# Row sums of a graph mask in a four-layer GNN kernel: folded slot by slot to 13 bf16 blocks and added inside TensorE's triangular products

## The chip, the cores and the metric

One core of one Trainium2 chip runs the whole program in one launch. The metric is the device time of one execution in microseconds (us), taken as the median of several runs. Names used below: TensorE (PE in the rows, its weight loads PEld), VectorE (DVE), ScalarE (ACT), GpSimd (POOL), and SyncE (SP), whose queue (SPq) issues the large loads.

## The reference, cut to what matters

Four graph layers share one 3327 x 3327 adjacency matrix `adj` (about 0.5 % of its entries are not zero). Each layer is followed by a residual sum and a layer norm.

```python
# layer 0: Chebyshev, K = 3: three products with adj
T_curr = L_tilde @ x ; out = x @ w[0] + T_curr @ w[1]
for k in range(2, K + 1):
    T_next = 2.0 * (L_tilde @ T_curr) - T_prev ; out = out + T_next @ w[k] ; ...
# layer 1: one product with adj, and its row sums
u_comm = Wt @ XB - jnp.sum(Wt, axis=1, keepdims=True) * XB
# layer 2: weights that decay with the rank of a neighbour from the end of its row
mask = (adj != 0) ; rank = jnp.cumsum(mask, axis=1) ; deg = rank[:, -1:]
k = jnp.minimum(deg, 100.) ; pos = rank - (deg - k)
w = mask * jnp.where(pos > 0, 0.5 ** (k - pos), 0.0) ; out = w @ (input @ weight) + bias
# layer 3: hyperbolic aggregation with adj / deg
```

Layer 2 needs, for each entry that is not zero, how many come after it in its row. The change touches the first step of that count.

## The kernel before, in words

The matrix is padded to 26 x 26 blocks of 128. A **slot** is 128 output rows with all 3328 columns, laid out so that its 26 blocks of 128 columns lie one behind another on 128 partitions (1664 KB). SBUF holds 13 slots, half the matrix, so each half is loaded anew in turn by `load_rows` on SP's queue. The 13 slots form four **chunks**, `CHUNKS = [(10, 3), (3, 4), (7, 3), (0, 3)]`: three "narrow" ones of 3 slots and one "wide" one of 4. Eight chunks, n = 0 to 7, make one product of the matrix with a 64-wide operand. Layer 0 takes three such passes (n = 0 to 7, 8 to 15, 16 to 23), layer 1 a fourth (n = 24 to 31). In each pass one half is still resident and the other is loaded while the first is worked on; pass 0 has to load both.

On TensorE, `product` runs 26 fp32 products for a chunk, 13 steps `h` of two. Between steps it does other work (`between`): at h = 4 `back` turns the product of the chunk before back to rows, which waits for ScalarE's copy of it (`to_sbuf`, L933); at h = 6 `counts_after` (L655 to L661).

On VectorE, iteration n of one loop (L1325 to L1348) does for chunk n: the first two pairs of `count_codes`, then `back_1`, `back_2` or `back_3` for chunk n-1 (the next operand; `back_3` holds a layer norm), then the row sums of chunk n (n up to 7, `count_rows` and `fold_rows`), then `base_codes`, then the other pairs of `count_codes`.

The count of layer 2 has three steps.

1. Row sums, `count_rows`: for a whole chunk, blocks 0 and 1 are turned into a mask in PSUM (fp32, L1267), then 12 instructions add the mask of two more blocks each (L1270); `fold_rows` brings the two columns of blocks together as bf16 in SBUF (L1280, L1282). VectorE does it for each of the 8 chunks: 15 instructions, 128x768 wide for a narrow chunk and 128x1024 for the wide one.
2. `counts_after`: one TensorE product with a strictly triangular 128 x 128 matrix (`tri_sb`) adds these sums over the partitions behind each one; `base_codes` (L1290) cuts the result at 100 and stores it as bytes; ScalarE sends it to DRAM (`store_base`).
3. `count_codes`: 26 running counts for each of the 8 jobs, two to a **pair** (L1320), 104 pairs in all. ScalarE turns each pair into codes (L952) and sends them to DRAM (L955). `PAIRS_IN` says how many pairs belong to iteration n, `JOB_ORDER` in which order the jobs come. A job's slots must stay until its counts are done, so SP waits for `v_rdy` (VectorE's counter of running counts) before it loads over them: for chunk 3 of the second half of pass 1 until 52, of the second half of pass 2 until 156.

What orders the work is written by hand: the program order on each engine and the semaphores between them. Only the lines of the row sums, of `counts_after` and the table `PAIRS_IN` are touched.

Of the kernel before, what the change touches and what calls it, by code (L numbers as in the profile page):

```python
# [38 lines left out]
P = 128  # L39
# [34 lines left out]
PAIRS_IN = {9: 6, 10: 7, 11: 7, 12: 7, 13: 9, 14: 6, 15: 6, 16: 5, 17: 7, 18: 5, 19: 5, 20: 5, 21: 8, 22: 6, 23: 5, 24: 4, 25: 3, 26: 3}  # L74
LATE_PAIRS = sum(count for at, count in PAIRS_IN.items() if at < 23)
ROW_STEPS = PAIRS + 2
# [74 lines left out]
def gnn_kernel(nc, a_blocks, xt, x_nat, wx, early, consts, few, late, tri, out):  # L151
    with ExitStack() as ctx:
# [84 lines left out]
        row_sums = [words(at, 256).bitcast(BF16) for at in (late_codes, late_codes + 256, late_codes + 512, own + 1088)]  # L237
        assert 256 * (STAGES - LATE_STAGES) <= NCONST
# [13 lines left out]
        def base_of(job):  # L252

            c = job % NC
            if job < NC:
                return wide_base[:, :] if c == WIDE else words(own + 1344 + 96 * NARROW.index(c), 96).bitcast(U8)
            return (late_base[:, :], counts[1][:, 0:4 * P], counts[2][:, 0:3 * P], late_base[:, :])[c]

        assert 1344 + 3 * 96 <= REGION

        def row_acc(n):

            return banks[:, 4:6, :].rearrange("p b w -> p (b w)")[:, 0:CHUNKS[n % NC][1] * 2 * P]

# [85 lines left out]
        rs = sem("row_sums_ready")  # L350
        after = sem("counts_after_done")
# [68 lines left out]
        def _(sp):  # L420
# [19 lines left out]
            for c in range(NC):  # L440
                sp.wait_ge(prod, c + 1)
                sp.wait_ge(rs, ROW_STEPS * (c + 1))
                load_rows(c, 0)
            for c in range(NC):
                sp.wait_ge(prod, 2 * NC + c + 1)
                if c < 2:
                    sp.wait_ge(rs, ROW_STEPS * (NC + c + 1))
# [161 lines left out]
        def _(pe):  # L609
# [57 lines left out]
            for k in range(2):  # L667
                for c in range(NC):
# [6 lines left out]
                    if n >= 2:  # L675
                        between[6] = lambda n=n: counts_after(n - 2)
                    product(n, c, CHUNKS[c], k * HB + CUM[c], blocks(X0), first_half + second_half, {}, between)

            for p, src, order in ((1, T1, second_half + first_half), (2, X0, first_half + second_half)):
                for k in range(2):  # L680
                    for c in range(NC):
# [3 lines left out]
                        if n < 2 * NC + 2:  # L685
                            between[6] = lambda n=n: counts_after(n - 2)
# [236 lines left out]
        def _(act):  # L923
# [34 lines left out]
            for n in range(6 * NC):  # L958
# [6 lines left out]
                if 3 <= n <= JOBS:  # L965
                    store_base(n - 3)
                if n == JOBS:
                    store_base(n - 2)
                if n == JOBS + 1:
                    store_base(n - 2)  # L970
# [156 lines left out]
        def _(dve):  # L1127
# [128 lines left out]
            def count_rows(n, steps):  # L1256

                c = n % NC
                s0, cnt = CHUNKS[c]
                acc = row_acc(n).rearrange("p (s w) -> p s w", s=cnt)  # L1260
                for k in steps:
                    a = a_flat[:, s0:s0 + cnt, 2 * k * P:(2 * k + 2) * P]
                    if k == 0:
                        dve.wait_ge(arrived, n // NC * HB + CUM[c])
                        if n:
                            dve.wait_ge(rs, n * ROW_STEPS)
                        dve.tensor_scalar(acc, a, 0.0, None, ALU.not_equal).then_inc(rs, 1)  # L1267
                    else:
                        dve.wait_ge(rs, n * ROW_STEPS + k)
                        dve.scalar_tensor_tensor(acc, a, 0.0, acc, ALU.not_equal, ALU.add).then_inc(rs, 1)  # L1270

            def fold_rows(n):

                cnt = CHUNKS[n % NC][1]
                acc = row_acc(n).rearrange("p (s u w) -> p s u w", s=cnt, u=2)
                sums = split(row_sums[n % 4], cnt)
                dve.wait_ge(rs, n * ROW_STEPS + PAIRS)
# [565 lines left out]
```

## Time and profile before

| what | us |
|---|---|
| median of 3 runs (782.83 to 784.52) | 782.87 |
| the profiled execution, its own time | 784.85 |
| its span, first to last instruction | 783.0 |
| PE busy / DVE busy / ACT busy / POOL busy in the span | 646.7 / 613.8 / 336.8 / 148.1 |

The profiled execution is 1.98 us above the median, and its span leaves 1.85 us outside the first and the last instruction. Busy shares are means over stages that have different limits, so they are read by stage: pass 0 lies at 23 to 138 us, pass 1 up to 235, pass 2 up to 326, pass 3 up to 433; layers 2 and 3 follow.

### The profile page before, as it was taken

What the parts mean: (1) busy time and instruction counts of PE and PEld (TensorE: products, weight loads), DVE (VectorE), ACT (ScalarE), POOL (GpSimd) and SP (SyncE); (2) the same over time, 40 slices, a digit from 0 to 9 for tenths busy, and PEclk for the clock granted to TensorE, in tenths of its full rate; (3) what the DMA queues carried; (4) which work ended last, traced back from release to release, by engine and by line L of the source; (5) the groups of instructions that cost most, each with busy time, mean ns of one, the idle gap of its engine ahead of it and who ended that gap; (6) DMA issues with size and microseconds to landing.
All of it is one profiled execution on the core that took longest, in us unless ns stands there. A gap on an engine that the chain in (4) does not pass through costs nothing.

```text
span 783.0 us, 9941 instructions
## 1 busy us (share of the span) xinstructions
PE 646.7 (83%) x3456; PEld 272.9 (35%) x3456; DVE 613.8 (78%) x1268; ACT 336.8 (43%) x380; POOL 148.1 (19%) x130
## 2 busy tenths in 40 slices
PE   5589597889989997899999677773599999998770
PEld 5234233334434443345444322322422233232230
DVE  0749999988887888769636787896687888889867
ACT  0100000036666555456434677660365555555352
POOL 0000000000000000000000000000088888776640
PEclk9979888999989999899999899996799999999995
DMA  8999991199945997352999994000005577554001
GB/s 308 404 404 403 405 405 53 30 360 407 407 179 195 410 409 283 125 220 103 371 403 408 409 409 173 1 1 5 1 0 209 185 305 291 190 218 175 0 1 46
DMA packets 67952, 182.29 MB, mean 233 GB/s; under 512 B 4539, under 2 KB 18811, under 8 KB 67835
## 3 DMA queue, kind: packets, MB, share of 16 engines
q1 hardware_dynamic: 51772, 170.12, 56.0%
q10 hardware_dynamic: 16128, 11.51, 4.5%
q8 instruction: 29, 0.48, 0.2%
q14 instruction: 23, 0.19, 0.1%
HBM read 169.26 MB, written 12.35 MB: 232 GB/s over the span
## 4 chain that ended last, share of the span: by engine, by line
PE 39%; DVE 36%; DMA 10%; issue 6%; ACT 6%; ACTq 1%; POOL 1%; SPq 0%; DVEq 0%; POOLq 0%
DVE banks L1270 11%; PE banks L632 11%; PE banks L800 9%; DMA slots<-a_blocks 7%; PE banks L842 5%; DVE slots L1372 4%; DVE work L1320 4%; PE banks L843 4%; PE banks L757 2%; PE banks L764 2%; ACT work L952 2%; ACT cst L952 2%; DMA codes<-work 2%; DVE slots L1637 1%; PE banks L615 1%
## 5 line engine op out<-in xcount | busy, mean ns | idle before, releaser
L632 PE MATMUL banks<-slots,work 128*64 128x384 f32 (+1 forms) x1664 | 319.8, 537 | 33.7 <-POOLq L580 22.7
L603 POOL TENSOR_TENSOR slots<-slots 128x512 f32<-128x512 f32 (+1 forms) x126 | 147.9, 1201 | 609.3 <-DVE slots L1637 609.1
L632 PEld LDWEIGHTS banks<-slots,work 128*64 128x64 f32 x1664 | 119.5, 142 | 201.5 <-issue 171.3
L1320 DVE SCALAR_TENSOR_TENSOR work<-slots,work 128x384 uint8<-128x384 f32 (+1 forms) x205 | 121.0, 590 | 23.3 <-ACT cst L952 5.9
L1071 ACT ACTIVATE slots<-banks,cols 128x1024 f32<-128x1024 f32 (+1 forms) x91 | 95.5, 1052 | 88.7 <-PE banks L843 71.8
L1270 DVE SCALAR_TENSOR_TENSOR banks<-slots,banks 128x768 f32<-128x768 f32 (+1 forms) x96 | 98.7, 1028 | 3.3
L800 PE MATMUL banks<-slots,work 128*64 128x512 f32 (+1 forms) x364 | 93.2, 592 | 1.4 <-POOL slots L603 1.4
L933 ACT COPY work<-banks 128x384 f32<-128x384 f32 (+1 forms) x32 | 16.2, 505 | 145.1 <-PE banks L632 138.7
L952 ACT ACTIVATE work<-work,cols 128x768 uint8<-128x768 uint8 (+1 forms) x60 | 60.1, 1002 | 42.7 <-DVE work L1320 28.4
L989 ACT ACTIVATE slots<-slots,cols 128x1152 uint16<-128x1152 uint8 x54 | 64.8, 1247 | 27.2 <-PE banks L764 27.2
L1637 DVE SCALAR_TENSOR_TENSOR slots<-slots,banks 128x1024 f32<-128x1024 f32 (+1 forms) x63 | 71.3, 1139 | 6.3 <-ACT slots L1071 5.5
L842 PE MATMUL banks<-slots 128*128 128x512 bf16 (+1 forms) x182 | 66.8, 371 | 7.0 <-DVE slots L1643 3.9
L757 PE MATMUL banks<-slots,work 128*128 128x416 bf16 x208 | 46.6, 349 | 26.4 <-DVE slots L1372 26.3
L843 PE MATMUL banks<-slots 80*128 80x512 bf16 (+1 forms) x182 | 66.2, 367 | 0.0
L1372 DVE TENSOR_TENSOR slots<-slots 128x1664 bf16<-128x1664 bf16 x52 | 53.0, 1020 | 0.3
L952 ACT ACTIVATE cst<-work,cols 128x768 uint8<-128x768 uint8 (+1 forms) x44 | 42.6, 968 | 15.0 <-ACT cst L952 7.3
L842 PEld LDWEIGHTS banks<-slots 128*128 128x128 bf16 x182 | 17.7, 97 | 85.3 <-issue 25.3
L1637 DVE SCALAR_TENSOR_TENSOR banks<-slots,banks 128x1024 f32<-128x1024 f32 (+1 forms) x28 | 32.3, 1153 | 12.2 <-ACT slots L1071 10.5
L1643 DVE TENSOR_TENSOR slots<-banks,slots 128x512 f32<-128x512 f32 (+1 forms) x56 | 34.0, 649 | 3.3 <-DVE banks L1637 0.5
L757 PEld LDWEIGHTS banks<-slots,work 128*128 128x128 bf16 x208 | 16.5, 99 | 54.5 <-DVE slots L1372 36.4
L1358 DVE TENSOR_SCALAR slots<-slots 128x512 uint16<-128x512 uint8 x54 | 22.6, 424 | 11.4 <-PE banks L764 10.6
L800 PEld LDWEIGHTS banks<-slots,work 128*64 128x64 f32 x364 | 18.4, 136 | 32.5 <-issue 22.9
(182 smaller groups left out, 512.2 us busy)
## 6 DMA issues: line engine op xcount, KB each, us to landing
slots<-a_blocks SPq DMA_DIRECT2D x73, 1664.0 KB, 19.9
slots<-a_blocks SPq DMA_DIRECT2D x4, 6656.0 KB, 19.7
slots<-codes SPq DMA_DIRECT2D x6, 672.0 KB, 15.2
codes<-work ACTq DMA_DIRECT2D x41, 96.0 KB, 5.5
slots<-codes SPq DMA_DIRECT2D x6, 624.0 KB, 11.3
codes<-cst ACTq DMA_DIRECT2D x37, 96.0 KB, 6.3
slots<-a_blocks SPq DMA_DIRECT2D x1, 3328.0 KB, 12.0
codes<-work ACTq DMA_DIRECT2D x19, 128.0 KB, 1.7
```

Of the source, the lines that this page charges most:

```text
L603: pool.tensor_tensor(s, s, a6(t % 2, 2 * h + u, cnt), ALU.mult).then_inc(mul_p, 1)
L632: last = pe.matmul(banks[side * D:(side + 1) * D, c % 2, 0:cnt * P], operand[:, order[at], :], a_slot[:, s0:s0 + cnt, order[at], :], start ...
L757: pe.matmul(banks[:, bank, 0:QUARTER], split_of(NB - t)[:, 0, 0:2 * D], wt[(half * CODES + t - 1) % WEIGHT_RING][:, n * QUARTER:(n + 1) * ...
L800: return pe.matmul(banks[side * D:(side + 1) * D, bank, 0:cnt * P], nf[:, jb, :], s[:, 0:cnt * P], start=(jb < 2), stop=(jb >= NB - 2))
L842: pe.matmul(o, ua[:, jb * P:(jb + 1) * P], chunk_of(va, t, w), start=True, stop=False)
L843: last = pe.matmul(o, ub[:, jb * P:(jb + 1) * P], chunk_of(vb, t, w), start=False, stop=True)
L952: act.activation(stage[to][:, 0:2 * w], counts[pair % 3][:, 0:2 * w], ACT.Relu, bias=cols[:, 3:4], scale=-1.0).then_inc(cv, 1)
L1071: act.activation(sq[q % 2][:, :, 0:w], form_pair(q, w), ACT.Square, bias=cols[:, 10:11]).then_inc(q_done, 1)
L1270: dve.scalar_tensor_tensor(acc, a, 0.0, acc, ALU.not_equal, ALU.add).then_inc(rs, 1)
L1320: dve.scalar_tensor_tensor(split(counts[pair % 3][:, u * w:(u + 1) * w], cnt), a_slot[:, s0:s0 + cnt, NB - 1 - (2 * i + u), :], 0.0, split ...
L1372: dve.tensor_tensor(w, w, wt[u % WEIGHT_RING], ALU.subtract).then_inc(w_rdy, 1)
L1637: dve.scalar_tensor_tensor(f if by_vector else s[:, :, 0:w], sq[q % 2][:, :, 0:w], FAR, f, ALU.add, ALU.mult)\
```

## The change

The row sums are no longer made for a chunk in PSUM. For each slot, VectorE makes two instructions of 128x1664: the first writes the mask of blocks 0 to 12 as bf16 into one of two SBUF tiles (`masks`, one of them in the room of `cst`, the other in `work`), the second adds the mask of blocks 13 to 25. TensorE then adds the 13 blocks itself: 13 triangular products of 128 columns for each slot, into one PSUM region. The counts of a slot can start when that slot has landed. A new semaphore `rs_used` holds VectorE back until the slot two before has been added. In each chunk all slots but the last are added ahead of the chunk's product, and the last one at h = 6; before, the counts of chunk n-2 were made at h = 6 of chunk n. `base_codes(n - 1)` now follows the row sums of chunk n, one chunk sooner; `store_base` too, and the running counts begin at n = 8 instead of 9.

```diff
-PAIRS_IN = {9: 6, 10: 7, 11: 7, 12: 7, 13: 9, 14: 6, 15: 6, 16: 5, 17: 7, 18: 5, 19: 5, 20: 5, 21: 8, 22: 6, 23: 5, 24: 4, 25: 3, 26: 3}
+PAIRS_IN = {8: 5, 9: 7, 10: 7, 11: 7, 12: 6, 13: 8, 14: 6, 15: 5, 16: 5, 17: 7, 18: 5, 19: 5, 20: 5, 21: 7, 22: 6, 23: 5, 24: 4, 25: 2, 26: 2}
...
-            def counts_after(n):
+            def counts_after(n, slots_in):
 
-                c = n % NC
-                pe.wait_ge(rs, ROW_STEPS * (n + 1))
+                k, c = divmod(n, NC)
                 pe.wait_ge(b8, n - 1) if n >= 2 else pe.wait_ge(xw_sb, len(XW_GROUPS))
-                w = CHUNKS[c][1] * P
-                pe.matmul(banks[:, 6 + n % 2, 0:w], tri_sb[:, 0, :], row_sums[n % 4][:, 0:w], start=True, stop=True)\
-                    .then_inc(after, 1)
+                for i in slots_in:
+                    nth = k * HB + CUM[c] - CHUNKS[c][1] + i
+                    pe.wait_ge(rs, 2 * nth + 2)
+                    for b in range(HB):
+                        last = pe.matmul(banks[:, 6 + n % 2, i * P:(i + 1) * P], tri_sb[:, 0, :], masks[nth % 2][:, b * P:(b + 1) * P],
+                                         start=(b == 0), stop=(b == HB - 1))
+                    last.then_inc(rs_used, 1)
...
-                    if n >= 2:
-                        between[6] = lambda n=n: counts_after(n - 2)
+                    counts_after(n, range(CHUNKS[c][1] - 1))
+                    between[6] = lambda n=n, c=c: counts_after(n, [CHUNKS[c][1] - 1])
                     product(n, c, CHUNKS[c], k * HB + CUM[c], blocks(X0), first_half + second_half, {}, between)
...
+                for i in range(cnt):
+                    nth = k * HB + CUM[c] - cnt + i
+                    dve.wait_ge(arrived, nth + 1)
+                    if nth >= 2:
+                        dve.wait_ge(rs_used, nth - 1)
+                    mask = masks[nth % 2]
+                    dve.tensor_scalar(mask, a_flat[:, s0 + i, 0:HB * P], 0.0, None, ALU.not_equal).then_inc(rs, 1)
+                    dve.wait_ge(rs, 2 * nth + 1)
+                    dve.scalar_tensor_tensor(mask, a_flat[:, s0 + i, HB * P:NB * P], 0.0, mask, ALU.not_equal, ALU.add).then_inc(rs, 1)
...
             for n in range(6 * NC + 1):
-                if n == 0:
-                    count_rows(0, range(PAIRS))
-                    fold_rows(0)
+                if n < 2 * NC:
+                    count_rows(n)
+                if 1 <= n <= 2 * NC:
+                    base_codes(n - 1)
                 count_codes(n, slice(0, 2))
                 if n:
                     (back_1, back_2, back_3)[(n - 1) // (2 * NC)]((n - 1) % (2 * NC))
...
-                if 2 <= n < 2 * NC + 2:
-                    base_codes(n - 2)
                 count_codes(n, slice(2, None))
```

How this moves the instructions is shown at two places. First VectorE in pass 0, the iteration of one narrow chunk: before, n = 3.

```order
L1227 COPY work<-banks 128x192
L1229 TENSOR_TENSOR work<-banks,work 128x192
L1267 TENSOR_SCALAR banks<-slots 128x768
L1270 SCALAR_TENSOR_TENSOR banks<-slots,banks 128x768 x12
L1280 CAST work<-banks 128x384
L1282 TENSOR_TENSOR work<-banks,work 128x384
L1290 TENSOR_SCALAR wide_base<-banks 128x512
```

and now, n = 3 (line numbers are those of the changed file; L1258 and L1260 are the two instructions of a slot, L1268 is `base_codes`, L1219 and L1221 are `back_1`):

```order
L1258 TENSOR_SCALAR work<-slots 128x1664
L1260 SCALAR_TENSOR_TENSOR work<-slots,work 128x1664
L1258 TENSOR_SCALAR cst<-slots 128x1664
L1260 SCALAR_TENSOR_TENSOR cst<-slots,cst 128x1664
L1258 TENSOR_SCALAR work<-slots 128x1664
L1260 SCALAR_TENSOR_TENSOR work<-slots,work 128x1664
L1268 TENSOR_SCALAR work<-banks 128x384
L1219 COPY work<-banks 128x192
L1221 TENSOR_TENSOR work<-banks,work 128x192
```

Fifteen instructions of the chunk became six, and `back_1` moved behind the row sums.

Second TensorE in pass 0, around a product of a narrow chunk: before (L632 is `product`, L642 `back`, L660 `counts_after`).

```order
L632 MATMUL banks<-slots,work 64x384 x22
L642 MATMUL banks<-work 128x128 x3
L632 MATMUL banks<-slots,work 64x384 x4
L660 MATMUL banks<-work,tri_sb 128x512
L632 MATMUL banks<-slots,work 64x384 x22
```

and now (L627 is `product`, L637 `back`, L657 `counts_after`):

```order
L657 MATMUL banks<-cst,tri_sb 128x128 x13
L657 MATMUL banks<-work,tri_sb 128x128 x13
L627 MATMUL banks<-slots,work 64x384 x8
L637 MATMUL banks<-work 128x128 x3
L627 MATMUL banks<-slots,work 64x384 x4
L657 MATMUL banks<-cst,tri_sb 128x128 x13
L627 MATMUL banks<-slots,work 64x384 x14
```

One wide triangular product per chunk became 39 of 128 columns (52 for the wide chunk), two thirds of them ahead of the product.

## Rows read from the trace of the kernel before

**Rows 1.** The page: granted TensorE clock and GB/s in 40 slices of 19.6 us.
```profile
PEclk9979888999989999899999899996799999999995
GB/s 308 404 404 403 405 405 53 30 360 407 407 179 195 410 409 283 125 220 103 371 403 408 409 409 173 1 1 5 1 0 209 185 305 291 190 218 175 0 1 46
```
**Rows 2.** Timeline of PE, passes 0 to 3: start, us, what, count, [idle before <-releaser].
```profile
23.57 10.33 PE L632 MATMUL banks<-slots,work 128*64 128x384 f32 x52 [3.45 <-issue]
...
131.55 0.59 PE L660 MATMUL banks<-work,tri_sb 128*128 128x512 bf16 x1 [4.49 <-DVE work L1290]
...
180.88 0.94 PE L642 MATMUL banks<-work 128*128 128x128 f32 x6
...
190.43 0.94 PE L642 MATMUL banks<-work 128*128 128x128 f32 x6
...
222.84 5.38 PE L632 MATMUL banks<-slots,work 128*64 128x384 f32 x16 [3.73 <-POOLq L580]
...
316.88 4.65 PE L632 MATMUL banks<-slots,work 128*64 128x384 f32 x16 [7.58 <-POOLq L580]
...
338.76 3.23 PE L632 MATMUL banks<-slots,work 128*64 128x384 f32 x16
...
393.37 1.94 PE L632 MATMUL banks<-slots,work 128*64 128x512 f32 x8 [1.73 <-POOLq L580]
```
**Rows 3.** Timeline of DVE, 98 to 113 us: one narrow chunk's row sums.
```profile
98.13 0.95 DVE L1267 TENSOR_SCALAR banks<-slots 128x768 f32<-128x768 f32 x1
...
113.12 1.22 DVE L1267 TENSOR_SCALAR banks<-slots 128x1024 f32<-128x1024 f32 x1
```
**Rows 4.** Timeline of DVE: where the running counts start, and pass 2.
```profile
162.56 2.41 DVE L1320 SCALAR_TENSOR_TENSOR work<-slots,work 128x384 uint8<-128x384 f32 x4
...
272.98 0.35 DVE L1248 TENSOR_TENSOR work<-banks,work 128x192 f32<-128x192 f32 x1
...
277.38 6.17 DVE L1320 SCALAR_TENSOR_TENSOR work<-slots,work 128x384 uint8<-128x384 f32 x10 [0.21 <-DVE work L1215]
...
298.35 9.97 DVE L1320 SCALAR_TENSOR_TENSOR work<-slots,work 128x384 uint8<-128x384 f32 x16 [0.21 <-DVE work L1215]
...
327.60 3.73 DVE L1320 SCALAR_TENSOR_TENSOR work<-slots,work 128x512 uint8<-128x512 f32 x5
...
338.20 0.36 DVE L1212 TENSOR_TENSOR work<-work,small 128x189 f32<-128x189 f32 x1
```
**Rows 5.** Timeline of SP's queue: the loads issued.
```profile
153.37 2.34 SPq L438 DMA_DIRECT2D slots<-a_blocks  x3
...
244.76 1.48 SPq L438 DMA_DIRECT2D slots<-a_blocks  x3
...
256.76 7.71 SPq L438 DMA_DIRECT2D slots<-a_blocks  x4
...
299.57 1.48 SPq L438 DMA_DIRECT2D slots<-a_blocks  x3
```
**Rows 6.** Timeline of DVE, 549 to 554 us: 1664-wide instructions in SBUF.
```profile
549.51 1.03 DVE L1655 CAST slots<-work 128x1664 bf16<-128x1664 f32 x1 [1.03 <-issue]
...
551.58 1.89 DVE L1658 TENSOR_TENSOR slots<-work,slots 128x1664 bf16<-128x1664 f32 x1
```
**Rows 7.** Timeline of PE, 128-column bf16 products, each with its own weight load.
```profile
555.67 1.95 PE L874 MATMUL banks<-tri_sb,slots 128*128 128x128 bf16 x16 [0.26 <-ACT slots L1082]
...
560.89 1.18 PE L874 MATMUL banks<-tri_sb,slots 128*128 128x128 bf16 x18 [0.63 <-ACT slots L1082]
```
**Rows 8.** The two stretches of rows 7 by windows; the column before the last two is the granted clock.
```profile
560.90:562.00 1.10, 1.10 (x18) 1.01 (x18) 0.34 (x1) 0.59 (x2) 0.00 (x0) 1.00 0.00 0
553.50:557.80 4.30, 3.84 (x32) 3.17 (x32) 3.96 (x24) 2.99 (x4) 0.00 (x0) 0.50 0.00 0
```
**Rows 9.** Timeline of ACT: the first copies, and one coding of a narrow pair.
```profile
20.16 1.73 ACT L927 COPY work<-banks 128x448 f32<-128x448 f32 x4 [18.13 <-PE banks L615]
...
203.20 0.94 ACT L952 ACTIVATE work<-work,cols 128x768 uint8<-128x768 uint8 x1 [0.46 <-ACT work L952]
```

More of the change, by code:

```diff
@@ L236, in gnn_kernel @@
                 [cst[:, 256 * n:256 * (n + 1)].bitcast(U8) for n in range(STAGES - LATE_STAGES)]
-        row_sums = [words(at, 256).bitcast(BF16) for at in (late_codes, late_codes + 256, late_codes + 512, own + 1088)]
-        assert 256 * (STAGES - LATE_STAGES) <= NCONST
+        HALF_ROW = HB * P // 2
+        masks = [ap.bitcast(BF16) for ap in (cst[:, 0:HALF_ROW], words(own + 576, HALF_ROW))]
+        assert max(256 * (STAGES - LATE_STAGES), HALF_ROW) <= NCONST and 576 + HALF_ROW == 1408
         def stage_of(pair):
@@ L255, in base_of @@
             if job < NC:
-                return wide_base[:, :] if c == WIDE else words(own + 1344 + 96 * NARROW.index(c), 96).bitcast(U8)
+                return wide_base[:, :] if c == WIDE else words(own + (0, 96, 1408)[NARROW.index(c)], 96).bitcast(U8)
             return (late_base[:, :], counts[1][:, 0:4 * P], counts[2][:, 0:3 * P], late_base[:, :])[c]
-        assert 1344 + 3 * 96 <= REGION
-        def row_acc(n):
-            return banks[:, 4:6, :].rearrange("p b w -> p (b w)")[:, 0:CHUNKS[n % NC][1] * 2 * P]
+        assert 2 * 96 <= 3 * D and 1408 + 96 <= REGION
         code_at = [10 * SLOT, 8 * SLOT]
@@ L349, in gnn_kernel @@
         spl_rdy = sem("split_ready")
-        rs = sem("row_sums_ready")
-        after = sem("counts_after_done")
+        rs = sem("slot_masks_ready")
+        rs_used = sem("slot_masks_summed")
         b8 = sem("base_codes_ready")
@@ L964, in _ @@
                 to_sbuf(n, c, CHUNKS[c])
[L965 to L970, printed above, removed]
+                if 1 <= n <= JOBS:
+                    store_base(n - 1)
                 store_codes(n, slice(3, None))
@@ L1253, in back_3, with count_rows @@
                 dve.sem_inc(xf_rdy, 1)
[L1256 to L1258 removed]
+            def count_rows(n):
+                k, c = divmod(n, NC)
                 s0, cnt = CHUNKS[c]
[L1260 to L1277, printed above, removed]
[L1278 to L1282 removed]
+                for i in range(cnt):
[7 more added lines that the diff above has]
+                    dve.scalar_tensor_tensor(mask, a_flat[:, s0 + i, HB * P:NB * P], 0.0, mask, ALU.not_equal, ALU.add).then_inc(rs, 1)
             def base_codes(n):
                 w = CHUNKS[n % NC][1] * P
[L1287 removed]
+                dve.wait_ge(rs_used, n // NC * HB + CUM[n % NC])
                 if n == JOBS - 1:
@@ L1376, in _ @@
                 s0, cnt = CHUNKS[c]
+                if m == 0:
+                    for at in NARROW:
+                        dve.wait_ge(b8_st[at], 16)
                 x2 = rows(X2, k, s0, cnt)
```

21 lines of the change are left out of this document (2 added, 19 removed).

## The prediction

> **What bounds the kernel now.** I read the page's slices first [rows 1]. DMA moves 400 GB/s and more from 20 to 117 us, then 53 and 30: pass 0 is loaded at full rate, its two halves are in by about 120, and then nothing loads for 35 us. So whatever ends pass 0 after 120 us isn't DMA. The timeline of TensorE says what it is [rows 2]. A narrow chunk takes 9.55 us (180.88 to 190.43), which splits into 8.6 of `product` and 0.95 of `back`. In chunk 7 TensorE stops for 4.49 us ahead of the triangular product, for VectorE, which is behind with the row sums. In chunks 8 and 9 it stops again. One narrow chunk costs VectorE 14.99 us (98.13 to 113.12) [rows 3], against TensorE's 9.55. Pass 0 is bound by DMA, and from 100 us on by VectorE.
>
> VectorE's delay goes on. The running counts can only start at 162.56 [rows 4]. From there to 320 us VectorE hardly rests, and loads wait for its count. The load for chunk 23 needs count 156, so it goes out at 299.57 [rows 5], in the VectorE row that starts at 298.35 [rows 4], and TensorE stops 7.58 us until 316.88 [rows 2]: 17.3 us from issue to start. Chunk 15 stops for 3.73 in the same way. At 338.76 TensorE goes on in chunk 24 just after VectorE has written the last operand of pass 3 (338.20 + 0.36). From there to 433 TensorE is the bound, but for 1.73 us ahead of chunk 29, whose load waits until all 208 counts are done. **So the quantity to follow is the start of the running counts, and then VectorE's chain to 338.56.**
>
> **VectorE's cost of a slot.** Two 1664-wide instructions take the place of a chunk's fifteen. The second has two inputs, one of them fp32, as a 1664-wide TENSOR_TENSOR has: 1.89 us [rows 6]. The first has one input in SBUF and bf16 out, as the CAST of 1.03 us [rows 6]. If this comparison ran at the two-input rate it would be 1.89; I take 1.03, since input and output types and places are the same. With 0.07 for two semaphores a slot is 2.99 us, a narrow iteration 3 x 2.99 + 0.55 (`base_codes`) + 0.7 (`back_1`) = 10.2 in place of 14.99.
>
> **TensorE's cost of a slot.** 13 products of 128 columns. The nearest rows are bf16 of that width, each with its own weight load: 18 in 1.18 us, of which about 0.25 is the end of the last one, so 0.055 apart; at the other level 16 in 1.95, so 0.11 apart [rows 7]. The windows show a granted clock of 1.00 and 0.50 there, 2.4 and 1.2 GHz [rows 8]. With 0.1 us for coming in and out of another kind of product, a slot costs 13 x 0.057 + 0.1 = 0.85 us at full clock, 1.53 at half. Between I take 0.85 and a tenth of the difference: in pass 0 the clock was 0.8 to 0.9 [rows 1] with TensorE waiting 20 us, and now it waits less. A narrow chunk becomes 9.55 + 2.55 = 12.1 us, a wide one (12.0 between the two loads that answer to the ends of chunks 16 and 17 [rows 5]) becomes 15.4.
>
> The Trainium skill, "TensorE: Matmul & The Clock Gate", section "Back-to-back issue gap", gives about 81 ns for pairs of weight load and 128-column product, where rows 7 show 55 at full clock. By it a slot would be 1.15 us.
>
> **Pass 0, step by step.** VectorE can begin when ScalarE's first copies end, 20.16 + 1.73 = 21.9 [rows 9]. Slots land every 4.2 us (1664 KB at 404 GB/s), so the first two are there: masks at 24.9 and 27.9. Their sums, cold, end at 29.3, and only now does `product` 0 start; before it was 23.57 [rows 2]. It ends at 29.3 + 10.3 + 0.9 = 40.5. For a wide chunk three slots are summed first, and with two masks the third can be made only when the first is summed: 40.5 + 0.85 + 3.0 + 0.85 = 45.2. Chunk 1 ends at 58.1, and the others follow at 12.1 each (12.3 behind the wide one, whose `back` is longer): products start at 59.8, 72.1, 84.2. Chunk 5 pays the wide stall of 3.0 again: 99.3, ends 112.2; chunk 6 starts at 113.9, chunk 7 at 126.2. The last slot lands at about 122, so DMA no longer stops TensorE from chunk 2 on; VectorE, 10.3 us after the start of a product, is ready with the second mask of the next chunk just as TensorE asks for it. The last sum is done 5.75 us into chunk 7: **the running counts start at 132.0, not 162.6.** Chunk 9 ends at 158.2 (before: 153.4 for chunk 8 [rows 5] + 4.2 + 12.0 = 169.6).
>
> **The chain of running counts.** In iterations 8 to 10 VectorE waits for TensorE's `back` (5, 3.5 and 1 us). From there it goes by ScalarE, which needs 0.94 + 0.46 = 1.40 for a narrow pair [rows 9] and about 1.6 for a wide one. With the new table 26 pairs are done at 180; 17 more narrow and 13 wide ones with five `back_2` of 0.7 come to 48, so iteration 16 ends at 228. TensorE, at 9.55 and 12.0 a chunk from 158.2, is there at the same time, and the load for chunk 15 is no longer late. In pass 2 an iteration is 4.4 (`back_3`, 272.98 to 277.38) + 6.1 (five pairs) [rows 4]. Iteration 17 with its 7 pairs and three more end at 275, which is pair 78, since the new table has it in iteration 20. So chunk 23 starts at 275.1 + 17.3 = 292.4 in place of 316.9. That is 24.5 us, but not the end. To the last operand of pass 3 VectorE still has four `back_3`, 13 narrow and 7 wide pairs (1.5 each, 3.73 us for five counts [rows 4]): 44.8 us, to 319.9, where before it was 338.56. Chunk 24 waits there some 6 us: **18.7 us are left of 24.5.** From then on all is as before, except that iterations 25 and 26 have a pair less each, so that the load for chunk 29 is 1.5 us less late: 20.2. The tenth of half clock takes back 0.068 x 23 slots = 1.5. Moved `base_codes` and `store_base` cost nothing in themselves: they are the same instructions, covered by VectorE's slack of a few us in iterations 8 to 10. Gain: 18.7 us. Against the profiled execution 784.85 - 18.7 = 766.2; it stood 1.98 above the median, so the median becomes **764**.
>
> **Rivals.**
> - *VectorE's comparison runs at the two-input rate* (1.89 in place of 1.03). Then VectorE paces pass 0: 12.85 for a narrow chunk in place of 12.1, 0.86 more in each wide stall and 1.7 at the start, 8 us in all: 772. For it: the instruction before, of the same kind but into PSUM, was at the full 0.95 us for 768 [rows 3]. Against: that writes PSUM, this doesn't.
> - *The triangular products are slower.* At half clock all through, 0.68 x 23 = 15.6 more than at full: 778.5. At 81 ns, 0.3 x 23 = 7 more: 770, which is the skill's rule named above. For it: the half clock shows up after every longer wait.
> - *Slower than before.* Each product waits for its own weight load and the clock stays at half: 0.11 + 0.11 a product, 2.96 us a slot, 2.1 x 23 = 48 us more. TensorE then bounds pass 0 alone, and the time is 783 - 20 + 48, about 811. It decides from 0.85 + 20/23 = 1.72 us a slot on, 125 ns a product. Against: rows 7 have weight loads and products overlapping, at either level.
> - *More than forecast.* TensorE keeps up with DMA (chunk 7 at 122, not 126) or VectorE loses less in iterations 8 to 11: 4 to 8 us more, 756 to 760.
> - *No change*: the earlier start is lost again at chunk 24, if VectorE there lags by 20 instead of 6 us.
>
> **How the numbers follow.** Forecast 0.55 (758 to 770), slower products 0.15, comparison at the two-input rate 0.10, more than forecast 0.08, no change 0.05, slower 0.07. The range leaves out the slower case, no change and the edges: 754 to 779. 0.3 %, 2.3 us, is about what a measurement of this kernel can tell from no change. Faster 0.88, same 0.05, slower 0.07.
>
> **What would show it.** The comparison at 1.0 us and the addition at 1.9. Thirteen triangular products in 0.75 to 0.85 us. The first `product` near 29, later than before. The first running count near 132. A load issue near 275 where 299.57 was, no stop ahead of chunk 15, under 1 us ahead of chunk 23, and a new stop in chunk 24 that VectorE ends. I am wrong if TensorE in pass 0 waits for masks in every narrow chunk, or if the running counts start early and chunk 24 isn't earlier.

## The result, and the profile after

| what | before | with the change |
|---|---|---|
| median of 4 runs, us | 782.85 (782.31 to 784.52) | 775.54 (772.93 to 777.64) |
| the profiled execution, its own time and its span, us | 784.85, 783.0 | 775.92, 774.1 |
| PE, DVE, ACT busy, us | 646.7, 613.8, 336.8 | 660.1, 573.5, 336.8 |

The ratio is 0.9906, with a 95% interval from 0.9882 to 0.993: faster by 7.3 us, 0.9%, which is small but clear of the spread. The forecast was 18.7 us. The sign was right and the range held the time, but more than half of the forecast gain is missing, so the question is where 11.4 us went.

The page of the changed kernel, granted clock and GB/s in 40 slices of 19.35 us, for [rows 1]:

```profile
PEclk9999999999989999899999899996699999999995
GB/s 299 403 404 404 405 405 97 109 409 407 408 95 267 409 404 270 74 275 104 407 403 407 411 353 144 1 0 6 1 0 219 182 306 288 187 231 178 0 1 47
```

The eights of pass 0 have become nines. The gap between the passes is now two slices at 97 and 109 GB/s (before 53 and 30), and behind it stand three at 407 to 409: from 155 to 213 us DMA rests nowhere.

**Pass 0**, timeline of VectorE with the first two slots:

```profile
22.63 1.03 DVE L1258 TENSOR_SCALAR cst<-slots 128x1664 bf16<-128x1664 f32 x1 [1.52 <-ACT work L923]
23.69 1.89 DVE L1260 SCALAR_TENSOR_TENSOR cst<-slots,cst 128x1664 bf16<-128x1664 f32 x1
25.50 1.02 DVE L1258 TENSOR_SCALAR work<-slots 128x1664 bf16<-128x1664 f32 x1
```

A slot costs 2.87 us from start to start (22.63 to 25.50). TensorE at the beginning, at the wide chunk 5 and in chunk 7 (L627 is `product`, L637 `back`, L657 the triangular products), for [rows 2]:

```profile
25.73 1.55 PE L657 MATMUL banks<-cst,tri_sb 128*128 128x128 bf16 x13 [4.97 <-DVE cst L1260]
28.50 1.57 PE L657 MATMUL banks<-work,tri_sb 128*128 128x128 bf16 x13 [1.23 <-DVE work L1260]
30.00 6.24 PE L627 MATMUL banks<-slots,work 128*64 128x384 f32 x24
36.17 0.90 PE L657 MATMUL banks<-cst,tri_sb 128*128 128x128 bf16 x13
...
45.69 0.90 PE L657 MATMUL banks<-work,tri_sb 128*128 128x128 bf16 x13 [2.39 <-DVE work L1260]
...
100.35 0.90 PE L657 MATMUL banks<-cst,tri_sb 128*128 128x128 bf16 x13 [2.40 <-DVE cst L1260]
101.19 3.65 PE L627 MATMUL banks<-slots,work 128*64 128x512 f32 x16
...
128.37 2.80 PE L627 MATMUL banks<-slots,work 128*64 128x384 f32 x16
...
133.41 0.90 PE L657 MATMUL banks<-work,tri_sb 128*128 128x128 bf16 x13
```

The stop of 4.49 us in chunk 7 is gone. What is left are the first slots and one stop of 2.4 us in each wide chunk. The next two views are VectorE from the start of the running counts to the last operand of pass 3 (for [rows 4]) and SP's loads (for [rows 5]):

```profile
134.82 2.39 DVE L1298 SCALAR_TENSOR_TENSOR work<-slots,work 128x384 uint8<-128x384 f32 x4
142.45 0.36 DVE L1219 COPY work<-banks 128x192 f32<-128x192 f32 x1 [5.24 <-PE banks L637]
...
149.84 1.15 DVE L1298 SCALAR_TENSOR_TENSOR work<-slots,work 128x384 uint8<-128x384 f32 x2 [1.94 <-ACT cst L948]
...
162.04 1.15 DVE L1298 SCALAR_TENSOR_TENSOR work<-slots,work 128x384 uint8<-128x384 f32 x2 [3.89 <-ACT work L948]
...
222.76 0.36 DVE L1228 SCALAR_TENSOR_TENSOR work<-banks,work 128x192 f32<-128x192 f32 x1 [4.49 <-PE banks L637]
...
328.97 0.36 DVE L1204 TENSOR_TENSOR work<-work,small 128x189 f32<-128x189 f32 x1
```

```profile
148.41 91.33 SPq L433 DMA_DIRECT2D slots<-a_blocks  x16
...
285.16 1.60 SPq L433 DMA_DIRECT2D slots<-a_blocks  x3
...
333.31 2.80 SPq L433 DMA_DIRECT2D slots<-a_blocks  x3
```

The counts start at 134.8 instead of 162.6. But chunk 8, whose end releases the first load over a slot of pass 0, ends at 148.4 instead of 153.4: **28 us on one chain, 5 on the other.** TensorE from chunk 15 to chunk 24, for [rows 2]:

```profile
205.16 6.03 PE L627 MATMUL banks<-slots,work 128*64 128x384 f32 x36
216.21 5.39 PE L627 MATMUL banks<-slots,work 128*64 128x384 f32 x16 [5.02 <-POOLq L575]
...
303.61 2.80 PE L627 MATMUL banks<-slots,work 128*64 128x384 f32 x16 [0.75 <-POOLq L575]
308.44 0.88 PE L637 MATMUL banks<-work 128*128 128x64 f32 x6 [2.03 <-ACT work L929]
...
321.23 1.54 PE L637 MATMUL banks<-work 128*128 128x64 f32 x6 [3.37 <-ACT work L929]
322.70 6.02 PE L627 MATMUL banks<-slots,work 128*64 128x384 f32 x20
...
331.75 3.23 PE L627 MATMUL banks<-slots,work 128*64 128x384 f32 x16
```

Chunk 15, which the prediction had on time, waits 5.02 us for its slots, longer than the 3.73 of before. And behind the wait come 16 products in 5.39 us, where 128.37 shows 16 in 2.80. The windows show the granted clock of these two stretches (the column before the last two):

```profile
116.10:118.70 2.60, 2.60 (x17) 1.01 (x16) 2.56 (x3) 0.00 (x0) 0.00 (x0) 1.00 1.03 404
216.30:221.50 5.20, 5.20 (x16) 1.60 (x16) 1.83 (x3) 3.82 (x4) 0.00 (x0) 0.50 0.26 88
```

So this stop costs 5.0 us of waiting and 2.6 us at 1.2 GHz behind it. (The kernel before paid the same 2.6 behind its stop: 5.38 us for 16 products at 222.84 in [rows 2].) VectorE gets it too: the `back` of chunk 14 is issued at h = 4 of chunk 15, so at 222.76 VectorE has waited 4.49 us for it, and its counts from there on to the last operand at 329.33 start that much later.

There is a second such place, ahead of chunk 24. TensorE waits 3.37 us for ScalarE's copy of a product, which stands behind three pairs of codes, and then takes 1.54 us for the 6 products of `back` (0.88 at 308.44) and 6.02 us for 20 products that take 3.45 us in the kernel before. The granted clock there is 0.50 to 0.56. This half clock costs 3.2 us, and TensorE goes on in chunk 24 at 331.75, 2.4 us after VectorE's last operand; in the kernel before it was 0.2 us (338.76 after 338.56). The new stop in chunk 24 that VectorE was to end did not come.

What DMA did ahead of chunk 15, 150 to 216 us (q1 holds the loads, q10 the stores that ScalarE issues; packets, MB, share of 16 engines, then issues with KB each):

```profile
DMA packets 12730, 26.25 MB, mean 398 GB/s; under 512 B 988, under 2 KB 6087, under 8 KB 12725
...
q1 hardware_dynamic: 6846, 22.09, 83.3%
q10 hardware_dynamic: 5879, 4.09, 18.7%
...
codes<-cst ACTq DMA_DIRECT2D x18, 96.0 KB, 6.3
codes<-work ACTq DMA_DIRECT2D x18, 96.0 KB, 6.2
```

From chunk 8's end to chunk 15's start, 148.41 to 216.21, DMA carries the 13 slots of the second half (22.1 MB) and the codes of some 40 pairs, and those take 18.7% of 66 us, 12.3 us. The prediction counted no stores.

### The profile page after: what moved, and what is told of

Its sections match the earlier page's. It is cut to its first block, busy times and chain, and to the rows that moved or that the text cites. A ratio compares the mean times of both kernels' runs of the same rounds, so it can differ in the third digit from the quotient of the medians.

```text
span 774.1 us, 10542 instructions
## 1 busy us (share of the span) xinstructions
PE 660.1 (85%) x3772; PEld 290.6 (38%) x3786; DVE 573.5 (74%) x1200; ACT 336.8 (44%) x380; POOL 148.0 (19%) x130
## 4 chain that ended last, share of the span: by engine, by line
PE 58%; DVE 25%; DMA 5%; ACT 5%; issue 4%; SPq 1%; POOL 1%; ACTq 1%; DVEq 0%; POOLq 0%
PE banks L627 24%; PE banks L796 9%; DVE work L1298 5%; DVE slots L1341 4%; PE banks L838 4%; PE banks L839 4%; DMA slots<-a_blocks 3%; PE banks L657 3%; PE banks L753 2%; PE banks L760 2%; PE banks L637 2%; ACT work L948 2%; DVE slots L1609 2%; PE banks L610 1%; SPq L433 1%
## 5 line engine op out<-in xcount | busy, mean ns | idle before, releaser
L627 PE MATMUL banks<-slots,work 128*64 128x384 f32 (+1 forms) x1664 | 312.4, 526 | 6.0 <-POOLq L575 6.0
L627 PEld LDWEIGHTS banks<-slots,work 128*64 128x64 f32 x1664 | 115.6, 139 | 165.5 <-issue 152.5
L838 PE MATMUL banks<-slots 128*128 128x512 bf16 (+1 forms) x168 | 61.6, 371 | 6.5 <-DVE slots L1615 3.9
L948 ACT ACTIVATE cst<-work,cols 128x768 uint8<-128x768 uint8 (+1 forms) x45 | 43.6, 968 | 18.7 <-DVE work L1298 9.2
L637 PE MATMUL banks<-work 128*128 128x128 f32 (+1 forms) x156 | 24.3, 296 | 7.9 <-ACT work L929 7.9
L796 PEld LDWEIGHTS banks<-slots,work 128*64 128x64 f32 x364 | 18.3, 135 | 32.6 <-issue 23.4
## 6 DMA issues: line engine op xcount, KB each, us to landing
slots<-a_blocks SPq DMA_DIRECT2D x1, 3328.0 KB, 11.4
```

The lines of the kernel that those rows point to most:

```text
L627: last = pe.matmul(banks[side * D:(side + 1) * D, c % 2, 0:cnt * P], operand[:, order[at], :], a_slot[:, s0:s0 + cnt, order[at], :], start ...
L796: return pe.matmul(banks[side * D:(side + 1) * D, bank, 0:cnt * P], nf[:, jb, :], s[:, 0:cnt * P], start=(jb < 2), stop=(jb >= NB - 2))
L838: pe.matmul(o, ua[:, jb * P:(jb + 1) * P], chunk_of(va, t, w), start=True, stop=False)
L948: act.activation(stage[to][:, 0:2 * w], counts[pair % 3][:, 0:2 * w], ACT.Relu, bias=cols[:, 3:4], scale=-1.0).then_inc(cv, 1)
```

## The experiments

All were compared with the kernel before, run on the same chip; its median was 781.95 to 782.56 us in these comparisons, so differences between kernels of different comparisons carry up to 1 us of that. Medians in us; the last three columns are read from the profiled execution of each: the end of chunk 8 (SP issues the first load over it), the start of chunk 15, and the end of chunk 24 (SP's next load). That execution is one of the runs and not the median: e2's was its slowest (780.62), e7's its fastest (767.93).

| kernel | median | ratio, 95% interval | chunk 8 | chunk 15 | chunk 24 |
|---|---|---|---|---|---|
| before | 782.85 | 1 | 153.4 | 222.8 | 340.3 |
| the change | 775.54 | 0.9882 to 0.993 | 148.4 | 216.2 | 333.3 |
| e1 small stores | 767.44 | 0.9783 to 0.9841 | 148.2 | 210.5 | 326.2 |
| e2 old table | 776.28 | 0.9904 to 0.9954 | 148.6 | 215.7 | 333.6 |
| e3 ScalarE's order | 774.34 | 0.9866 to 0.9916 | 150.9 | 217.7 | 331.8 |
| e4 wide chunk early | 769.18 | 0.98 to 0.9854 | 144.4 | 212.2 | 326.2 |
| e5 sums twice | 787.40 | 1.0033 to 1.0071 | 162.8 | 230.6 | 346.4 |
| e6 before, small stores | 781.77 | 0.9978 to 1.0014 | 153.0 | no stop | 337.2 |
| e7 chunk 0 early too | 771.67 | 0.985 to 0.9902 | 144.3 | 211.9 | 326.0 |
| e8 two-input comparison | 781.66 | 0.9994 to 1.0025 | 155.2 | 223.2 | 337.4 |
| e9 e4 and e3 | 767.42 | 0.9786 to 0.9855 | 145.3 | 212.4 | 326.5 |
| e10 e4 and e1 | 764.12 | 0.9746 to 0.981 | 145.7 | 208.1 | 321.7 |
| e11 counts moved behind chunk 15 | 780.25 | 0.9968 to 1.0012 | 148.2 | 214.2 | 337.3 |

In every row with full stores, chunk 15 starts 66 to 69.5 us after chunk 8's end. That is the pattern to explain.

**e1, the stores made small in the change.** The same counts and codes, an eighth of the bytes. ScalarE's queue fills the rest of these rows once after chunk 6, and a flag is set by hand, so the output of layers 2 and 3 has no meaning. The main lines:

```diff
-                    act.dma_start(codes[job][:, (2 * i + 1) * w:(2 * i + 3) * w], stage[to][:, 0:2 * w])\
+                    part = 2 * w if pair >= 3 * PAIRS else w // 4
+                    act.dma_start(codes[job][:, (2 * i + 1) * w:(2 * i + 1) * w + part], stage[to][:, 0:part])\
```

> The changed kernel, but the codes of the first 39 pairs (three jobs) are sent to DRAM only in an eighth of their bytes; the room is filled with constants by ScalarE's queue after chunk 6, while no load runs, and the flag that chooses the near branch of layer 3 is set by hand. The last layer's values mean nothing; all instructions of the engines are the same. Theory A (DMA): since the end of chunk 8 at 148.4 us DMA moves the 13 slots of pass 1 and the code stores at 408 GB/s without a gap, so the load for chunk 15 lands when 22 MB of slots and some 4 MB of stores are through, at 216.2. With seven eighths of the stores gone it lands by 208 and chunk 15 starts when TensorE is ready, 211; the stop of 5.0 us and the half clock behind it (2.6 us) go, and the time is 6 to 8 us below the changed kernel's. Theory B (counts): the load for chunk 15 waits for count 52, which VectorE reaches at 183.8 because ScalarE holds it up; then chunk 15 starts at 216 as before and the time is within 1 us.

767.44 us. Timeline of TensorE and the DMA queues from 150 to 210 us:

```profile
204.51 8.61 PE L628 MATMUL banks<-slots,work 128*64 128x384 f32 x52
213.98 0.94 PE L638 MATMUL banks<-work 128*128 128x128 f32 x6 [0.86 <-ACT work L930]
```

```profile
q1 hardware_dynamic: 6841, 22.08, 91.6%
q10 hardware_dynamic: 5472, 0.63, 7.3%
```

The run of 52 products goes straight from chunk 14 into chunk 15; no slot is waited for. DMA's rate falls from 400 GB/s at about 206 us, 58 us after chunk 8's end. Stores of 0.63 MB in place of 4.09 give 8.1 us: 5.7 of them are there at chunk 15's start and 7.1 at chunk 24's end, for the 5.0 of the stop and 2.6 of half clock that are gone. Count 52 comes at 183.6 us, as in the change (183.8), so the counts did not bring chunk 15 forward. DMA was the limit there.

**e6, the same in the kernel before** (the same edit at its L955).

> The kernel before, with the codes of the first 39 pairs sent to DRAM only in an eighth of their bytes, the room filled with constants by ScalarE's queue after chunk 6, and the flag of layer 3 set by hand, as in the first experiment. The last layer's values mean nothing. Theory A: in the kernel before, too, the landing for chunk 15 decides, so chunk 15 starts when TensorE is ready (219.1 in place of 222.84) and the time falls by 3 to 5 us. Rival (the chain of my prediction): from 162.6 on VectorE's running counts bind, whatever DMA does; chunk 23 still waits until 316 and the time falls by less than 1.5 us.

781.77 us, no change. The stop ahead of chunk 15 is gone here too, with count 52 only 0.9 us sooner (199.9 and 200.8). DMA ran at 407 GB/s from 180 to 215 us in the kernel before. So this stop was DMA's there as well, and not "in the same way" as chunk 23's, as the prediction read it. But chunk 23 still waits as in [rows 2]:

```profile
313.41 5.03 PE L633 MATMUL banks<-slots,work 128*64 128x384 f32 x16 [7.54 <-POOLq L581]
```

In the kernel before, VectorE's chain of counts was the limit behind chunk 15, as the prediction said; DMA stood close behind it. The change moved the first and uncovered the second. (In the two profiled executions chunk 23 starts 3.5 us sooner and chunk 24 ends 3.1 sooner than before, of which the medians show 0.6.)

**e2, the change with the old `PAIRS_IN`**, counts starting in iteration 9 as before.

> The changed kernel with the table PAIRS_IN of the kernel before: running counts begin with chunk 9, and pair 78 comes 3 pairs into iteration 21 and not at the end of 20. Theory A: VectorE's chain of counts still decides chunk 23 and the start of pass 3, so losing the early start costs 4 to 8 us against the changed kernel. Rival: chunk 15 is late by DMA in any case, VectorE has slack up to there, and the early start is worth nothing: within 1.5 us.

776.28 us, 0.7 us more than the change, with intervals that overlap. The counts start at 143.21, 8.4 us later than in the change and still 19 us earlier than before. Count 52 comes 7.6 us later (191.4 and 183.8), and chunk 15 still starts at 215.7: the count isn't what it waits for. Chunk 23 waits 8.21 us again, until 309.51, but chunk 24 ends at 333.6 as with the new table (333.3). So the last 8.4 us of the earlier start are worth nothing that can be measured. Part of that is chance: VectorE's last operand comes 2.6 us later here (331.89 and 329.33), but TensorE, which has no wait for ScalarE and no half clock at 321 us in this kernel, is there with it (332.08), and in the change it is only there at 331.75. What the other 19 us are worth, no run takes apart.

**e3, ScalarE codes five pairs before it waits for the product.** In iteration 8 and 9 ScalarE's copy of the product stands behind three pairs, and the further pairs behind the copy: VectorE's waits of 1.94 and 3.89 us at 149.84 and 162.04.

```diff
-                store_codes(n, slice(0, 3))
+                ahead = 5 if n in (8, 9) else 3
+                store_codes(n, slice(0, ahead))
```

> The changed kernel, but in iterations 8 and 9 ScalarE codes five pairs, not three, before its copy of the chunk's product, for which it waits until TensorE is through: VectorE's stops of 1.94 and 3.89 us behind ScalarE at 148 and 158 us should go, and count 52 come 3 to 4 us sooner than 183.8. Theory A (DMA sets chunk 15): chunk 15 starts at 216 as before, the time is within 1.5 us. Theory B (counts set it): chunk 15 starts 3 to 4 us earlier and the time falls by as much.

774.34 us, 1.2 less than the change, inside the interval. The two waits are gone, but the test was weaker than it was meant to be: count 52 came at 185.3 us, not 3 to 4 us sooner, mostly because chunk 8 ended 2.4 us later in this execution. What tells the theories apart is e2's count 52. The 2.4 us have a cause of their own. Behind the stop ahead of chunk 1 16 products take 5.35 us in place of 3.65, and at chunk 5:

```profile
101.38 1.57 PE L657 MATMUL banks<-cst,tri_sb 128*128 128x128 bf16 x13 [2.40 <-DVE cst L1261]
102.88 4.39 PE L627 MATMUL banks<-slots,work 128*64 128x512 f32 x16
```

The granted clock is 0.50 for the 13 and 0.83 for the 16. The change has the same stop of 2.40 us there and runs on at full rate (0.90 and 3.65).

**e4, the wide chunk's first slot added at h = 11 of the product before.** This takes away TensorE's stop of 2.4 us in chunks 1 and 5.

```diff
-                    counts_after(n, range(CHUNKS[c][1] - 1))
+                    counts_after(n, range(c == WIDE, CHUNKS[c][1] - 1))
+                    if c + 1 == WIDE:
+                        between[11] = lambda n=n: counts_after(n + 1, [0])
```

> The changed kernel, but the first slot of each wide chunk is summed at step 11 of the product before it, so that the mask of its third slot need not wait for the end of that product. The stops of 2.4 us ahead of chunks 1 and 5 go. My theory: pass 0 is bound by TensorE's own row of work, so chunk 8 ends 4 to 5 us earlier (143.5 to 144.5), the loads of pass 1 begin as much earlier, and the time is 4 to 5 us below the changed kernel's. Rival: DMA or VectorE takes over at once (the last slot lands at 122 to 123), and it is under 1.5 us.

769.18 us, **6.4 less than the change**, and nothing is left out. Chunk 8 ends 4.0 us sooner (144.39), chunk 15 starts 4.05 us sooner and still waits its 5.02 us:

```profile
212.16 4.93 PE L627 MATMUL banks<-slots,work 128*64 128x384 f32 x16 [5.02 <-POOLq L575]
```

That is what a stream of DMA that begins with chunk 8's end does. The theory had 4 to 5 us in all. The rest of the 6.4 comes behind chunk 23, where the half clock fell otherwise: the 20 products that took 6.02 us in the change take 3.45 here, and 52 products ahead of them 10.30 in place of 8.61. Nothing in the edit was meant to do that.

**e7, chunk 0's sums inside its own product too**, at h = 3, 5 and 8 (e4's edit kept).

> The wide_early version, and in chunk 0 the sums no longer stand ahead of the product but at its steps 3, 5 and 8, so that the product starts at about 24 in place of 29.3 us and chunk 1 at about 41.5 (when its last slot lands) in place of 43.8. TensorE's theory: everything to chunk 8 moves up until DMA binds (the last slot lands at 122 to 123, where chunk 7 starts at 124.2 now), so 1.5 to 2 us below wide_early. Rival: VectorE's masks come no sooner and nothing moves: within 0.5 us.

`product` 0 starts at 23.71 and not at 30.00, yet chunk 8 ends at 144.34 as in e4, and the time is 771.67 (767.93 to 774.88): no gain. The lead is lost step by step. Ahead of chunk 1 VectorE waits 0.79 us for a slot (37.87) and TensorE 2.21 us for its sum (40.88), and the next 16 products take 4.45 us in place of 3.65. Ahead of chunk 5 VectorE waits 0.37 us for a slot, TensorE 1.01 for the sum and 0.34 for a slot itself, and starts at 97.11, where e4 stood at 97.16. So up to chunk 5 the landing of the slots is a second bound of pass 0.

**e5, each slot's 13 triangular products issued twice.**

```diff
-                    for b in range(HB):
+                    for b in [*range(HB), *range(HB)]:
```

> The changed kernel with the 13 triangular products of each slot issued twice (the second round starts the sum anew, so the result is the same): 0.73 us more of TensorE for each of 26 slots. My theory now: TensorE's own row of work sets the end of chunk 8, that end sets the landing for chunk 15 (67 to 68 us later in all of the changed kernels), and from there on every version takes the same time. Then chunk 8 ends at about 164.5 in place of 148.4, chunk 15 starts at about 231, and the time is 14 to 17 us above the changed kernel's, slower than before. Rival: TensorE's work in pass 0 is partly covered by DMA, VectorE or later slack: 5 us or less.

787.40 us, 11.9 more than the change; chunk 8 ends 14.4 later. The timeline of TensorE in this kernel has the price of a product:

```profile
34.58 1.62 PE L657 MATMUL banks<-cst,tri_sb 128*128 128x128 bf16 x26
```

13 more in 0.72 us (1.62 - 0.90) is 55 ns apart, 18.7 us for 26 slots. Of these 14.4 arrive at chunk 8's end and 11.9 in the time, less than the 14 to 17 that were expected: the stops of 2.40 us shrink to 1.67, and the first 24 products of `product` 0 take 4.09 us in place of 6.24. Still, TensorE's work in pass 0 is on the path that sets the time, and most of it counts.

**e8, the comparison made with two inputs**, so that it takes 1.89 us and not 1.02:

```diff
-                    dve.tensor_scalar(mask, a_flat[:, s0 + i, 0:HB * P], 0.0, None, ALU.not_equal).then_inc(rs, 1)
+                    dve.scalar_tensor_tensor(mask, a_flat[:, s0 + i, 0:HB * P], 0.0, a_flat[:, s0 + i, 0:HB * P], ALU.not_equal, ALU.max).then_inc(rs, 1)
```

> The changed kernel with the first instruction of each slot in a form with two inputs, (a != 0) max a, which gives the same mask since all entries lie below 1: 1.89 us in place of 1.03 by the row of the second instruction. VectorE stands idle 2.2 us for each narrow chunk and more for a wide one, so most of 0.86 x 3 is covered; 0.4 to 0.8 us stay for a narrow chunk, 0.86 at each wide stall, 1.7 at the start: chunk 8 ends 4 to 8 us later and the time is 4 to 8 us above the changed kernel's. Rival: VectorE is off the path altogether in pass 0: under 1.5 us.

781.66 us, 6.1 more than the change, with chunk 8's end 6.8 later. Both lie in the 4 to 8 us expected. The rival in which the comparison runs at that rate had its size about right (8 us), and it would have taken away nearly all of the real gain.

**e9, e4's and e3's edits together.**

> The changed kernel with both orders that helped by themselves: the wide chunk's first slot is added at h = 11 of the product before (769.18 us by itself) and, in iterations 8 and 9, ScalarE codes five pairs instead of three before it waits for the product (774.34 by itself). Theory A (from chunk 8's end on DMA sets the landing for chunk 15, with slots and code stores in one stream): ScalarE's order moves only stores, so it adds no more than it did by itself: 768 to 769, chunk 15 near 212. Theory B (ScalarE's wait holds up VectorE's counts and these set the time): the earlier chunk 8 makes the wait longer and the order worth more, 765 to 766.

767.42 us (766.36 to 768.96), 1.8 less than e4 and between the two forecasts; chunk 15 at 212.4 is where theory A put it. It is the fastest kernel here that leaves nothing out, though its lead on e4 is inside the spread of either.

**e10, e4's and e1's edits together.**

> The wide chunk's first slot early, together with the small stores: of the first 39 pairs' codes only an eighth is stored (the rest of those rows is filled once with constant bytes, so the output of layers 2 and 3 has no meaning). By themselves the two gave 769.18 and 767.44 against the 775.54 of the change. Theory A (the limit up to chunk 15 is one stream of DMA that begins when chunk 8 ends): both shorten the same path one behind the other, 4 us earlier start and a shorter stream; with TensorE at 9.55 and 12.0 a chunk from 144.4 chunk 15 starts at about 206.5, and the gains add: 761. Theory C (with the stores away VectorE's counts bind at once, so the earlier start is lost in them): no better than 766.

764.12 us: 3.1 short of the sum that theory A gave, 1.9 better than theory C allowed. Chunk 8 ended at 145.7 here and not at 144.4, and from it everything follows as in e1: chunk 15 comes 62.4 us later in both (145.74 to 208.10, 148.18 to 210.54), the time that TensorE needs for the chunks between. The part of A on the chain holds; the gains add but for what pass 0 gave less this time.

**e11, eight pairs moved from iterations 12 and 13 to 15 to 19.**

```diff
-PAIRS_IN = {8: 5, 9: 7, 10: 7, 11: 7, 12: 6, 13: 8, 14: 6, 15: 5, 16: 5, 17: 7, 18: 5, 19: 5, ...
+PAIRS_IN = {8: 5, 9: 7, 10: 7, 11: 7, 12: 2, 13: 4, 14: 6, 15: 7, 16: 8, 17: 8, 18: 6, 19: 6, ...
```

> The changed kernel with another table: iterations 8 to 11 as they are, then 2 and 4 pairs in iterations 12 and 13 in place of 6 and 8, the eight pairs made up in iterations 15 to 19 (pair 78 in iteration 20 as before). Nothing is left out. Theory A (code stores between chunk 8 and chunk 15 share DMA with the slots): eight stores of 96 KB fewer in that stretch, about 2 us: chunk 15 at 214 instead of 216.2, and if VectorE's chain has the slack later, 773.5. Theory B (VectorE's chain of counts sets the later part): chunk 15 comes sooner too, but the chain is 8 pairs late at chunk 15 and is not caught up by chunk 23: 777 or more.

780.25 us. The timeline of TensorE shows both theories at work:

```profile
214.19 4.09 PE L627 MATMUL banks<-slots,work 128*64 128x384 f32 x16 [3.51 <-POOLq L575]
252.68 1.61 PE L637 MATMUL banks<-work 128*128 128x64 f32 x8 [3.13 <-ACT work L929]
267.23 1.54 PE L637 MATMUL banks<-work 128*128 128x64 f32 x6 [3.29 <-ACT work L929]
```

Chunk 15 is 2.0 us sooner, as A said of 8 stores fewer. But from there to chunk 24's end it takes 123.1 us in place of 117.1: the counts made up in iterations 15 to 19 hold ScalarE, and its copy of each product comes 3 us late. With this table there is no room behind chunk 15 for what is taken from the stretch before it.

## Why the prediction was right in sign and wrong in size

**Right: VectorE's slot.** 1.03 and 1.89 as in [rows 6], 2.87 us a slot for 2.99 forecast. **Right: TensorE's slot.** 13 products in 0.90 us with the end of the last one, 0.74 to 0.84 to the next work, 0.85 forecast; e5 puts a product at 55 ns. The Trainium skill, "TensorE: Matmul & The Clock Gate", section "Back-to-back issue gap", has about 81 ns for such pairs; e5 doesn't show that, and the rival that rested on it fell. The first two slots took 1.55 and 1.57 us, as the prediction had them; the granted clock of the profile is 1.00 there too, so what slowed them isn't shown.

**Nearly right: pass 0.** Forecast and measured starts: `product` 0 29.3 and 30.00, chunk 5 99.3 and 101.19, chunk 7 126.2 and 128.37, running counts 132.0 and 134.82, end of chunk 9 158.2 and 160.59. The 2.4 us are several small terms: `product` 0 starts 0.7 late, VectorE having begun at 22.63 and not 21.9, it takes 0.5 longer, and each wide product takes 0.4 longer (101.19 to 114.50, 13.3 us for 12.9). That TensorE would bound pass 0 was right in the main (e5), but VectorE is no more free of it (e8: 6.8 us for 0.86 more a slot), and slots are near (e7).

**Half right: the half clock.** The 1.5 us set aside for slower triangular products weren't needed in the change; after the first two slots they ran at full rate. In e3 one slot ran at half and products behind it too. The half clock came where no term had it, on fp32 products: 2.6 us behind the stop of chunk 15, which was to be gone, and 3.2 behind the wait of 3.37 us at 321 us.

**The step that failed: "the load for chunk 15 is no longer late."** It rested on count 52 alone. Count 52 did come in time, at about 184: 32 us before chunk 15 starts, where 22 us were enough in the kernel before (200.8 and 222.84). But the stretch between chunk 8's end and chunk 15's start has a second condition: 13 slots have to be loaded, and no term of the sum had their time. At the 4.2 us a slot that the prediction used in pass 0, they need 54.6 us, which fits between 148.4 and TensorE's 211.2. With the 12.3 us of the code stores in the same 16 engines they need 66.9; 67.8 were measured. The page of before had it to read: [rows 1] has two slices at 407 GB/s behind one at 360 in pass 1, and chunk 8's end to chunk 15's start was 69.5 us already (153.37 in [rows 5], 222.84 in [rows 2]). So of the change only the 5.0 us by which chunk 8 ends sooner, and 1.6 more, could pass: 6.6 us at chunk 15. The 1.6 are a hole in the stream of before, which the change closes: from 168 to 172 us DMA moved only 146 to 201 GB/s, since SP had to wait for chunk 9's end (168.66, now 160.59). The Trainium skill, "DMA: Bandwidth & Descriptors", section "Issuing engines are not separate DMA queues", says that DMAs of different issuing engines run on the same 16 engines and interleave; the rows of q1 and q10 in e1 and in the change agree.

**What hung on it.** By the working of the prediction TensorE would start chunk 15 at about 208.4 (158.2 + 4 x 9.55 + 12.0). It started at 216.2 and ran the first products 2.6 us slow: 2.4 from pass 0, 0.4 on the way, 5.0 of waiting and 2.6 of half clock are 10.4 us. The last operand of pass 3 was forecast for 319.9 and came at 329.33 (before 338.56), 9.4 late. The count that releases chunk 23 came at 285.2 in place of 275.1, chunk 23 at 303.6 in place of 292.4. So VectorE's chain gained 9.2 us and not 18.7, and 2.2 of these were lost again to the half clock ahead of chunk 24: the end of chunk 24 moved by 7.0 us. The stop of chunk 29 is gone: 8.9 us between the two spans, 7.3 between the medians. In e1, where the stop of chunk 15 is taken away, the last operand comes at 322.34, which is the forecast of 319.9 and the 2.4 us of pass 0; the chain behind chunk 15 was worked out right. The time of e1 is 15.1 us below the kernel before on the same chip (782.56), close to 18.7 less the 2.4 of pass 0.

**ScalarE** was taken as a rate (1.40 us a pair) and not as an order. Its copy of the product stands in the same program as the pairs, and VectorE waited for it in iterations 8 and 9; e3's 1.2 us are inside the spread, so the price is not shown. The same order makes TensorE wait 2.03 and 3.37 us for ScalarE's copy at 308 and 321 us, the second with half clock behind it; no run moves the copy there, and that is the next thing to try.

**The rivals.** "No change" described the right kind of thing, an earlier start that is lost again, but placed it at chunk 24 and on VectorE. A rival with DMA in it was missing.

Pass 0 differs by up to 2.7 us between executions with the same work in it: chunk 8 ends at 148.2 to 150.9 in the change, e1, e2, e3 and e11, at 144.4 to 145.7 in e4, e9 and e10. The traces show where: the first sums start between 25.0 and 26.4 us, the first 24 products take 4.77 to 6.24 us, and in e2, e3 and e11 half clock follows the stop ahead of chunk 1. What stays open: why the clock falls behind a stop of 2.40 us in one execution and not in the next, what the 19 us of earlier counts are worth that e2 leaves in, and how much of e2's 0.7 and e9's 1.8 us is real can't be told from these runs.

## What to carry to other kernels

When a change starts a chain earlier, list for every later load both conditions, the count that frees its room and the DMA time of all that goes out between, and give each a time of its own. Add small stores at the share of DMA's time that the profile gives them, not by their bytes. And where a kernel that moves work to TensorE gains, look next at where TensorE waits on its slot order: here one slot's sum, issued one product earlier, was worth nearly as much as the whole change (6.4 us and 7.3), though only 4.0 of the 6.4 are accounted for by it.

## What the hardware showed that was not expected

- Stores of 768 B a partition take more of DMA's time than their bytes: 4.09 MB of 26.25 (15.6%) took 18.7% of it, and the 0.63 MB of e1, in rows of 96 B, 7.3% beside 22.08 MB (the shares of all queues add up to 102% and 99%).
- Chains of 13 bf16 products with a weight load each went at 55 ns apart at a granted clock of 1.00 (e5). After the first wait of 4.97 us they took 1.55 us for 13, with a granted clock of 1.00 in the profile there too.
- A wait of 5.0 us ahead of fp32 products left TensorE at 0.50 of its clock for the next 5.2 us, so that the stop cost half as much again. In the other kernels with a stop of 3.5 to 5.2 us there the same 16 products took 4.09 to 5.38 us, 2.80 at full rate.
- A wait of 2.40 us can go either way: behind it the change ran on at full rate at chunks 1 and 5 (3.65 us for 16 products), e2, e3 and e11 took 5.34 to 5.35 us for them at chunk 1, and e3 4.39 at chunk 5. The wait of 0.75 us at 303.61 left the next 16 at their full rate.
